# Value products of four key tiles in one group, with three score banks and one value bank

**Trace summary.** How to read it: one execution, slowest core, us unless ns; L and a number is a source line. 1 busy time by engine, 2 the same in 40 slices (tenths; PEclk the granted TensorE clock), 3 DMA queues, 4 the chain that set the end, 5 groups by cost and what they waited for, 6 DMA issues and landing times.

```text
span 213.2 us, 4217 instructions; the slowest of 8 cores (211.1 to 213.2 us)
## 1 busy us (share of the span) xinstructions
PE 195.2 (92%) x1681; PEld 142.2 (67%) x1681; DVE 115.0 (54%) x252; ACT 114.3 (54%) x275; POOL 52.4 (25%) x51
## 2 busy tenths in 40 slices
PE   8688899979999999999977999969699999989995
PEld 8664657777755445444436999857477776678995
DVE  4276654899675575520323253337898987124412
ACT  2128479426856455456452356631467576870762
POOL 5615583220069993000001130016000000002200
PEclk9999999999999999999999699996999999999999
DMA  6999180000000499975980000079600000000000
GB/s 142 232 312 341 65 269 6 0 0 5 0 0 3 88 200 216 205 158 194 289 305 3 2 3 0 0 254 292 247 0 3 0 3 3 2 3 0 3 0 11
DMA packets 3601, 20.57 MB, mean 96 GB/s; under 512 B 545, under 2 KB 1045, under 8 KB 2431
## 3 DMA queue, kind: packets, MB, share of 16 engines
q1 hardware_dynamic: 3583, 20.32, 34.0%
HBM read 15.65 MB, written 0.06 MB: 74 GB/s over the span
## 4 chain that ended last, share of the span: by engine, by line
PE 73%; DVE 12%; DMA 6%; ACT 3%; SPq 2%; issue 2%; POOL 1%; ACTq 0%
PE ps L990 10%; PE ps L1256 7%; PE ps L983 7%; PE ps L1247 7%; PE ps L648 6%; DMA rows<-in_rows 6%; PE ps L1177 5%; PE ps L984 5%; PE ps L1191 4%; DVE xa_MP L783 3%; PE ps L117 3%; PE ps L506 3%; PE ps L225 2%; PE ps L499 2%; DVE xa_MX L773 2%; PE ps L629 2%
## 5 line engine op out<-in xcount | busy, mean ns | idle before, releaser
L748 ACT ACTIVATE arena<-ps 125x448 f32<-125x448 f32 x96 | 49.4, 541 | 31.5 <-PE ps L984 21.9
L783 DVE TENSOR_REDUCE xa_MP<-ps 112x1 f32<-112x500 f32 x72 | 45.8, 674 | 14.4 <-PE ps L648 13.7
L183 POOL TENSOR_TENSOR ln_rstd<-ln_var,minus_half 112x1 f32<-112x1 f32 x9 | 5.0, 560 | 106.3 <-DVE ln_var L167 106.3
L1283 ACT ACTIVATE arena<-ps,consts 128x112 f32<-128x112 f32 x64 | 17.2, 358 | 11.9 <-PE ps L1256 11.9
L990 PE MATMUL ps<-arena,ytw 125*64 125x448 f32 x96 | 22.1, 557 | 0.0
L1177 PE MATMUL ps<-Q,KS 128*125 128x224 f32 x96 | 20.3, 300 | 0.7 <-ACT arena L748 0.4
L983 PE MATMUL ps<-Q,YH 128*125 128x448 f32 x48 | 20.5, 427 | 0.2 <-ACT arena L748 0.2
L117 PE MATMUL ps<-minus_half 128*128 128x128 f32 x134 | 19.6, 296 | 0.9 <-POOL euler L1511 0.9
L117 PEld LDWEIGHTS ps<-minus_half 128*128 128x128 f32 x134 | 18.3, 211 | 2.1 <-issue 1.1
L983 PEld LDWEIGHTS ps<-Q,YH 128*125 128x125 f32 x48 | 8.8, 184 | 15.5 <-ACT arena L748 12.6
L1177 PEld LDWEIGHTS ps<-Q,KS 128*125 128x125 f32 x96 | 14.7, 186 | 6.0 <-ACT arena L748 3.7
(11 more groups left out here) (168 smaller groups left out, 294.1 us busy)
## 6 DMA issues: line engine op xcount, KB each, us to landing
W<-in_w SPq DMA_DIRECT2D x4, 2048.0 KB
KS<-W SPq DMA_DIRECT2D x12, 375.0 KB, 6.9
V<-in_fold SPq DMA_DIRECT2D x1, 1280.0 KB, 16.3
arena<-in_a SPq DMA_DIRECT2D x2, 512.0 KB, 12.3
arena<-in_a SPq DMA_DIRECT2D x1, 1024.0 KB, 6.1
arena<-in_a SPq DMA_DIRECT2D x3, 256.0 KB, 9.9
arena<-in_ctxT SPq DMA_DIRECT2D x1, 750.0 KB, 13.0
arena<-in_ctx SPq DMA_DIRECT2D x1, 672.0 KB
```

The source lines that it names most:

```text
L748: nc.scalar.activation(K.PT[:, st % 2, i, :], K.ps[0:TT, self.SCORE_BANKS[n % 2], 0:UC], ACT.Exp, scale=self.scale).then_inc(self.exp_done, 1)
L783: nc.vector.tensor_reduce(K.xa_MP[0:BR, i:i + 1], K.ps[0:BR, self.MAX_BANKS[n % len(self.MAX_BANKS)], 0:KC], axis=AX.X, op=ALU.max).then_i ...
```

**Starting point.**

| | us |
|---|---|
| median of 3 runs | 214.88 (214.81 to 216.45) |
| the profiled execution's own time | 215.26 |
| its span on the slowest core | 213.2 |
| spans of the 8 cores | 211.1 to 213.2 |
| PE (TensorE) busy | 195.2, 92% of the span |
| DVE (VectorE) busy | 115.0, 54% |
| ACT (ScalarE) busy | 114.3, 54% |
| first attention's units on this core | about 51.5 to 109.8 |
| second attention's units on this core | about 153 to 190.5 |

**Reference program.**

```python
q = jnp.einsum('bsc,hcd->bhsd', xn, wq)      # 16 heads, s = 56 queries
k = jnp.einsum('btc,hcd->bhtd', yn, wk)      # t = 1500 keys
v = jnp.einsum('btc,hcd->bhtd', yn, wv)
a = jax.nn.softmax(jnp.einsum('bhsd,bhtd->bhst', q, k) * D ** (-0.5), axis=-1)
...
o = jnp.einsum('bhst,bhtd->bhsd', a, v)
```

**Modification.** The value products of a step's four tiles are issued together, behind the second tile of the next step; the group that falls into the last step of a unit other than the last stands behind that step's fourth tile. Scores turn through three banks (3, 4, 6), and all units' values are summed in bank 5, so that a unit's first value product waits for the readout of the unit before. In the first attention ScalarE's readout of the values moves from step 1, tile 0 to step 0, tile 1. The background products that had bank 6 take bank 2, and the one that stood behind tile (1, 3) stands behind the value group at (1, 1).

```diff
-    BANKS = {"k": (1, 6, 0, 1, 6, 0), "y": (1, 0, 4, 6, 6, 6), "v": (0, 1, 3, 5, 7, 7)}
+    BANKS = {"k": (1, 6, 0, 1, 6, 0), "y": (1, 0, 4, 2, 2, 2), "v": (0, 1, 3, 5, 7, 7)}
...
-    MAX_BANKS, SCORE_BANKS, VALUE_BANKS = (0, 1, 7), (3, 4), (5, 6)
+    MAX_BANKS, SCORE_BANKS, VALUE_BANK = (0, 1, 7), (3, 4, 6), 5
...
-        if n >= 2:
-            pe.wait_ge(self.exp_done, n - 1)
+        if n >= len(self.SCORE_BANKS):
+            pe.wait_ge(self.exp_done, n - len(self.SCORE_BANKS) + 1)
...
-        if t == 0 and w >= 2:
-            pe.wait_ge(self.u_done, w - 1)
+        if t == 0 and w >= 1:
+            pe.wait_ge(self.u_done, w)
...
-            if k == 0 and w >= 1:
-
-                for half in range(self.layer.HALVES_AHEAD):
-                    self.pe_values(pe, st - 1, half)
...
-                if (st, i) in self.jobs_at:
+                for _ in range(self.jobs_at.count((st, i, 0))):
                     self.bg.pe(pe, 1)
-                if st >= 1 and i % 2 == 1 and (k >= 1 or i // 2 >= self.layer.HALVES_AHEAD):
-                    self.pe_values(pe, st - 1, i // 2)
+                if st >= 1 and (k, i) == ((2, 3) if k == 2 and w + 1 < UNITS else (k, 1)):
+                    for half in range(2):
+                        self.pe_values(pe, st - 1, half)
+                for _ in range(self.jobs_at.count((st, i, 1))):
+                    self.bg.pe(pe, 1)
...
-                if w >= 1 and (k, i) == (1, 0):
+                if w >= 1 and (k, i) == (0, 1):
                     self.act_finish(act, w - 1)
...
-    xa0 = CrossAttention(K, "xa0", 32 ** -0.5, xl0, bg, ((0, 2), (1, 1), (1, 3)))
+    xa0 = CrossAttention(K, "xa0", 32 ** -0.5, xl0, bg, ((0, 2, 0), (1, 1, 0), (1, 1, 1)))
```

More of the change, by code:

```diff
@@ L673, in pe_scores @@
                 pe.wait_ge(*r)
-        last = self.layer.pe_scores(K.ps[0:TT, self.SCORE_BANKS[n % 2], 0:UC], w, t)
+        last = self.layer.pe_scores(K.ps[0:TT, self.SCORE_BANKS[n % len(self.SCORE_BANKS)], 0:UC], w, t)
         last.then_inc(self.sc_done, 1)
@@ L686, in pe_values @@
                 pe.wait_ge(*r)
-        last = self.layer.pe_values(self.K.ps[:, self.VALUE_BANKS[w % 2], :], w, t,
+        last = self.layer.pe_values(self.K.ps[:, self.VALUE_BANK, :], w, t,
                                     self.K.PT[:, st % 2, 2 * half:2 * half + 2, :])
@@ L747, in act @@
                     act.wait_ge(self.pv_done, 2 * (st - 2) + i // 2 + 1)
-                nc.scalar.activation(K.PT[:, st % 2, i, :], K.ps[0:TT, self.SCORE_BANKS[n % 2], 0:UC], ACT.Exp,
+                nc.scalar.activation(K.PT[:, st % 2, i, :], K.ps[0:TT, self.SCORE_BANKS[n % len(self.SCORE_BANKS)], 0:UC], ACT.Exp,
                                      scale=self.scale).then_inc(self.exp_done, 1)
-                if w >= 1 and (k, i) == (1, 0):
+                if w >= 1 and (k, i) == (0, 1):
                     self.act_finish(act, w - 1)
@@ L755, in act @@
                     self.layer.act_aside(act)
-                if (st, i) in self.jobs_at:
+                for _ in range(self.jobs_at.count((st, i, 0)) + self.jobs_at.count((st, i, 1))):
                     self.bg.act(act, 1)
@@ L764, in act_finish @@
             act.wait_ge(self.pv_done, 2 * UNIT_STEPS * (w + 1))
-            self.layer.act_finish(self.K.ps[:, self.VALUE_BANKS[w % 2], :], w).then_inc(self.u_done, 1)
+            self.layer.act_finish(self.K.ps[:, self.VALUE_BANK, :], w).then_inc(self.u_done, 1)
     def dve_first_max(self, dve, n):
@@ L805, in dve_values @@
             dve.wait_ge(self.pv_done, 2 * UNIT_STEPS * (w + 1))
-            self.layer.dve_values(o, self.K.ps[:, self.VALUE_BANKS[w % 2], :], w, self.u_done)
+            self.layer.dve_values(o, self.K.ps[:, self.VALUE_BANK, :], w, self.u_done)
     def dve_finish(self, dve, o, w):
@@ L845 @@
     FIRST_BLOCKS = (0, 1, 2, 3)
-    HALVES_AHEAD, ROWS_AT, MAX_FIRST, MAX_AT = 1, (2, 2), 3, ((1, 1, 1, 1), (1, 1, 1, 1), (1, 1, 1, 1))
+    ROWS_AT, MAX_FIRST, MAX_AT = (2, 2), 3, ((1, 1, 1, 1), (1, 1, 1, 1), (1, 1, 1, 1))
     Q_BANKS, VB_BANK, O_BANKS, M_BANKS = (6, 7), 5, (0, 1), (5, 3, 2, 5)
@@ L1065 @@
     FIRST_BLOCKS = (0, 2, 1, 3)
-    HALVES_AHEAD, ROWS_AT, MAX_FIRST, MAX_AT = 1, (2, 1), 3, ((1, 1, 1, 1), (1, 1, 1, 1), (1, 1, 1, 1))
+    ROWS_AT, MAX_FIRST, MAX_AT = (2, 1), 3, ((1, 1, 1, 1), (1, 1, 1, 1), (1, 1, 1, 1))
     G_HEADS = 4
```

**Effect.** New time over old: 1.0039, so close to no change.

The changed kernel took 215.89 us (median of 20 runs, 214.97 to 218.20), the kernel before 215.24 us in the same series (20 runs, 214.17 to 217.15). The ratio is 1.0039, with a 95% interval of 1.0020 to 1.0058: 0.4 to 1.2 us slower. The comparison leaves disturbed runs out.

The account below looks back on a forecast made before the run. TensorE was taken to bound the first attention, VectorE's maxima the second. Terms: -2.9 + 1.6 + 0.9 + 0.8 + 0.8 + 0.2 = +1.4 us, giving 216.2 us, with 80% between 213.0 and 218.0 us.

Parts of the forecast that it names:

- a TensorE saving of 2.9 us: Both attentions: each has seven groups less by the order of the code, 14 x 0.21 = 2.9 us less on TensorE.
- The saving of a merged pair of half groups: Value matmuls on TensorE, both attentions: merging two halves into one group saves 0.21 us.
- That VectorE's maxima set the pace of the second attention: Second attention: VectorE's maxima set the pace, so four or so merges (0.8 us) in those units bring nothing.
- VectorE running dry behind a unit's first two tiles: Second attention: a full group there idles VectorE about 0.7 us, saving a 0.25 wait: +0.45 in two units, +0.9.
- The waits for the transposition in the first attention: First attention: without two halves before it, TensorE arrives early and waits about 0.8 us in two units, +1.6.
- The third score bank takes away only small waits: Scores in both attentions: a third bank removes only small waits; the sum gives it no term.
- The last unit of the second attention: No maxima there; groups wait for four exponentials while ScalarE runs dry: about +0.8, and its merge (0.2) is lost.

**Why the prediction was right in direction, and where its terms were off.**

The forecast was 216.2 us from 214.88, by the sum of its terms a loss of 1.4 us: a TensorE saving of 2.9 us that is more than given back. Measured were 215.89 us against 215.24 in one series, a loss of 0.4 to 1.2 us.

The sign owes something to luck. The forecast left out a gain, the third score bank (2.3 us of the two attentions), and a loss, a background product that waits about 0.9 us longer for its bank. By an estimate from the stages, 0.6 us of loss less that 0.9, the change without this wait would have come out 0.3 us faster; no run tried it.

**The main cause.** The longer groups of value products save TensorE time, but VectorE's row maxima set when their transposition can run, and TensorE works in program order behind it. The new places of the groups make VectorE later and TensorE earlier. In the second attention the transposition's weight load waited 1.66 us for VectorE instead of 0.35, VectorE ran dry for 0.71 us twice instead of once, and the unit maxima came 10.46 us apart instead of 9.88. Two runs show it. With VectorE reading half the columns, the same change made the first attention 1.90 us shorter instead of 0.47, and the second 0.40 us shorter instead of 1.09 longer. That run does not remove the cause altogether: in the second attention TensorE still waited, 0.83 us at the middle transposition, and the inner intervals were still 0.2 us longer than before. With the groups of the second attention moved to the ends of the steps, as many and as long, the unit maxima came 9.61 us apart and the kernel took 213.78 us, 0.67% less than the kernel before.

**The saving of a merged pair of half groups, forecast 0.21 us.** Right as a mechanism, a little small: 0.25 us, start to start.

**That VectorE's maxima set the pace of the second attention.** True only by a little. With VectorE reading half the columns in the kernel before, its inner intervals fell from 9.88 to 9.68 and 9.70 us: TensorE was next, 0.2 us behind.

**VectorE running dry behind a unit's first two tiles, forecast +0.45 us in each of two units.** Near in its sum: +0.58 and +0.57 us, with the 0.71 us of idle time in the trace and without the former wait of 0.25 ahead of the values' readout. But it is a difference of two parts. The banks alone, in the old order, brought these intervals down to 9.64 and 9.65 us, and the new order of the groups took them up by 0.8 each. TensorE's longer waits for the transposition in this attention (0.83, 1.35 and 1.58 us) were not in the forecast. By the forecast's own count two merges, 0.4 us, were left for the first stretch of this attention; 0.04 came.

**The waits for the transposition in the first attention, forecast 0.8 us in each of two units, +1.6.** Right in kind: the slack of 1.05 us was gone and TensorE waited in three units, 0.20, 0.38 and 0.83 us, 1.4 in all. The attention still gained 0.47 us, where the terms added up to a small loss of 0.1, and it did so although the background product's wait of about 0.9 us, which was not foreseen, lay in it. Part of this difference of some 1.5 us is the third score bank, which the forecast left out (0.63 us there); the larger saving per merge and the smaller waits make up another 0.5, and the rest is open.

**"The third score bank takes away only small waits".** This is the step that failed. With two score banks and the groups kept, the kernel took 218.43 us, and the two attentions were 2.31 us longer than with three. A group of the second attention keeps TensorE for 0.90 us, and ScalarE has meanwhile only the scores made ahead; with two banks a step without maxima took 2.86 us, with three 2.42. With the old order of halves the changed banks gave 1.03 us in the second attention, and 0.80 us were lost in the first, where each unit's first value product waited for the one value bank until ScalarE had read the unit before (0.24, 0.25 and 0.69 us).

**The last unit of the second attention, forecast +0.8 us and its merge lost.** Wrong by that step: it took 10.69 us against 10.70. With the banks changed and the old order kept it took 10.15 us, with the groups and two score banks 11.99. So the groups cost 0.54 us with three banks and 1.3 with two, and a loss by the groups and a gain by the bank cancel here. ScalarE's rows show it, first a step of the last unit before, from 185.09 to 187.60 (2.51 us):

```profile
185.09 0.98 ACT L748 ACTIVATE arena<-ps 125x448 f32<-125x448 f32 x2 [0.39 <-PE ps L1177]
186.23 0.98 ACT L748 ACTIVATE arena<-ps 125x448 f32<-125x448 f32 x2 [0.17 <-PE ps L1177]
187.60 0.98 ACT L748 ACTIVATE arena<-ps 125x448 f32<-125x448 f32 x2 [0.39 <-PE ps L1177]
```

It was idle twice per step, for 0.56 us together; in the changed kernel it is idle once, for 0.57 to 0.61 us, and the step takes 2.42.

The Trainium skill, "Perfetto Trace Analysis", Matmul Optimizations, advises that all eight PSUM banks should be used so that instructions can overlap. Both kernels use all eight; here the time hung on which role a bank had. Moved from values to scores, it was worth 1.0 us to the second attention in the old order; with the groups, scores in two banks instead of three cost that attention 1.7 us. The Trainium skill, "Perfetto Trace Analysis", Optimization Strategy, takes the same gap coming back on an engine that should be saturated as a possible sign of too few buffers. With two score banks the trace agrees: 0.76 and 0.77 us idle on ScalarE at the steps of the second attention's last unit. With three, 0.57 to 0.61 us stay, so the third bank does not close the gap.

What stays open: the third background product waited about 0.9 us longer for its bank, and no run took that apart from the rest. Nor was ScalarE's earlier readout of the values in the first attention tried by itself. The split between the late transposition and the dry VectorE is not clean either, since every run that moved a group of the second attention moved both.

**What to carry to other kernels.**

A merge that makes one engine's work cheaper also moves it: for each place that loses work, ask what the engine will now reach too early, and for each place that gains it, who will run dry meanwhile. Here a group ahead of the transposition hid the wait for VectorE's last maximum, and a group behind it hid the wait for ScalarE's rows. With the changed kernel's group moved from behind the transposition to ahead of it, the second attention became 1.0 us shorter and the first 1.25 us longer. Price each part of a change that comes as a package: the groups of the second attention cost 2.1 us on top of the banks, the banks alone gained 1.0 us there, and the sum of such terms says little about any of them.

**What the runs showed of the hardware.**

- A group of value products among scores and maxima cost TensorE more than its matmuls: with a group of four matmuls of 448 columns the starts of the rows around it stood 1.22 us apart, and 0.22 without one; four more matmuls in the same group added only 0.75 us. So some 0.25 us of each group's 1.00 is for standing alone. No run here separates what it is made of.
- Halving the columns of a row maximum (112 rows, 500 to 250 columns, out of PSUM) took one from 0.68 to 0.42 us: 0.16 us of it does not depend on the columns, if the cost grows evenly with them.
